# Turning the edge labels of layer 0 by transposing transfers

**Trace summary.** How to read it: one execution, slowest core, us unless ns; L and a number is a source line. 1 busy time by engine, 2 the same in 40 slices (tenths; PEclk the granted TensorE clock), 3 DMA queues, 4 the chain that set the end, 5 groups by cost and what they waited for, 6 DMA issues and landing times.

```text
span 1922.9 us, 45945 instructions
## 1 busy us (share of the span) xinstructions
PE 1877.3 (98%) x16843; PEld 1663.7 (87%) x16843; DVE 1307.5 (68%) x2706; ACT 783.1 (41%) x912; POOL 121.7 (6%) x206
## 2 busy tenths in 40 slices
PE   7589999999999999999999999999999999999999
PEld 4478888888888888888888888888888888888888
DVE  4999999999999999999983332122233555555553
ACT  0777767767777766776750100000001111111111
POOL 0001111111111111111110000000000000000000
PEclk9799999999999999999999999999999999999999
DMA  8589999999999999999985001400000211111111
GB/s 313 218 317 323 333 341 328 338 335 331 330 333 342 336 329 340 329 331 342 329 287 188 1 1 48 153 2 1 1 1 14 61 56 57 57 57 57 57 53 32
DMA packets 127272, 370.41 MB, mean 193 GB/s; under 512 B 12240, under 2 KB 65680, under 8 KB 94448
## 3 DMA queue, kind: packets, MB, share of 16 engines
q1 hardware_dynamic: 126928, 369.31, 54.6%
q0 software_dynamic: 160, 0.20, 0.1%
q10 hardware_dynamic: 128, 0.07, 0.0%
HBM read 327.49 MB, written 41.94 MB: 192 GB/s over the span
## 4 chain that ended last, share of the span: by engine, by line
PE 93%; DVE 1%; ACT 0%; DMA 0%; issue 0%; DVEq 0%; ACTq 0%; SPq 0%
PE bank L991 45%; PE bank L1041 23%; PE bank L1030 23%; PE bank L977 1%; ACT misc L419 0%; DMA aq_d<-misc 0%; DVE misc L626 0%; DVE misc L661 0%; DVE misc L644 0%; DVE misc L656 0%; DVE misc L649 0%; DVE misc L634 0%; DVE parts L676 0%; DVE x L916 0%; DVE misc L662 0%
## 5 line engine op out<-in xcount | busy, mean ns | idle before, releaser
L991 PE MATMUL bank<-z_region,misc 128*128 128x258 f16 x8192 | 915.4, 274 | 6.4 <-DVE misc L661 6.3
L991 PEld LDWEIGHTS bank<-z_region,misc 128*128 128x128 fp8e4 x8192 | 803.2, 98 | 107.8 <-issue 7.6
L419 ACT ACTIVATE misc<-stage_region 128x2048 uint8<-128x2048 f32 x252 | 474.1, 1905 | 109.5 <-DVE misc L649 85.4
L1041 PE MATMUL bank<-stage_region,f_region 128*128 128x256 f16 x4096 | 447.4, 273 | 0.0
L1030 PE MATMUL bank<-y_region,f_region 128*128 128x256 f16 x4096 | 447.3, 273 | 0.0
L1041 PEld LDWEIGHTS bank<-stage_region,f_region 128*128 128x128 fp8e4 x4096 | 400.7, 98 | 46.5
L1030 PEld LDWEIGHTS bank<-y_region,f_region 128*128 128x128 fp8e4 x4096 | 400.8, 98 | 46.4
L626 DVE TENSOR_SCALAR misc<-f_region,nf 128x4096 uint8<-128x4096 f32 x128 | 300.8, 2350 | 5.0 <-DMA f_region<-f_region 4.9
L661 DVE TENSOR_SCALAR misc<-misc 128x512 uint32<-128x512 uint32 x448 | 172.5, 421 | 19.2 <-issue 12.7
L544 ACT ACTIVATE sd<-mv,eps 128x1 f32<-128x1 f32 x64 | 18.8, 294 | 380.3 <-DVE mv L910 380.3
L527 ACT ACTIVATE misc<-bank 128x256 f32<-128x256 f32 x32 | 9.7, 390 | 386.5 <-PE bank L1030 386.5
(11 more groups left out here) (92 smaller groups left out, 907.5 us busy)
## 6 DMA issues: line engine op xcount, KB each, us to landing
stage_region<-in_adj SPq DMA_DIRECT2D x256, 1024.0 KB, 7.5
aq_d<-misc SPq DMA_DIRECT2D x64, 256.0 KB, 3.8
lt_d<-misc SPq DMA_DIRECT2D x64, 256.0 KB, 7.8
z_region<-aq_d SPq DMA_DIRECT2D x16, 1024.0 KB, 8.0
misc<-lt_d SPq DMA_DIRECT2D x64, 256.0 KB, 2.6
z_region<-in_in2T SPq DMA_DIRECT2D x8, 1024.0 KB, 15.9
y_region<-in_x SPq DMA_DIRECT2D x4, 1024.0 KB, 17.5
xt<-in_x SPq DMA_DIRECT2D x64, 64.0 KB, 3.2
```

Source lines behind the costliest of these rows:

```text
L419: act.activation(a[:, SLOT[k], :], stage[:, k, :], ACT.Copy, scale=float(3 << 2 * k)).then_inc(a_ready, 1)
L991: last = pe.matmul(acc(par, m), m_8[:, m, k % 2, i // HL, :, i % HL], z[:, t, m, 0:Z], start=(t == 0), stop=(t == T - 1))
L1041: last = pe.matmul(bank[4 + s][:, 0:2 * C], slab[:, r, t // HL, :, t % HL], z2[:, t, :], start=(t == 0), stop=(t == T - 1))
```

**Starting point.**

| | before |
|---|---|
| time, median of 3 runs (lowest to highest) | 1923.57 us (1923.46 to 1923.59) |
| profiled execution: its time, its span | 1924.66 us, 1922.9 us |
| mean granted TensorE clock | 0.992 of full speed |
| TensorE busy, whole span | 1877.3 us (98%) |
| VectorE busy, whole span | 1307.5 us (68%) |
| ScalarE busy, whole span | 783.1 us (41%) |
| busy from 500 to 900 us (layer 0): TensorE, VectorE, ScalarE | 400.0, 384.1, 283.3 us |
| the same stretch: share of the DMA engines, rate | 0.94, 335 GB/s |

**Task.**

```python
# layer 0
in_fts = inlayer2 @ W1.T
f1 = in_fts @ w2 + b2
f2 = in_fts @ w3 + b3
logits = adj * (f1[:, None] + f2[None, :])
coefs = softmax(leaky_relu(logits, 0.01) - 1e9 * (1 - (adj > 0)), axis=1)
x = layernorm(x + coefs @ x)
# layer 1, with evecs = adj
x_spec = adj.T @ (x * mass[:, None])
x_diffuse = adj @ (diffusion_coefs * x_spec)
out = layernorm(x + x_diffuse)
```

**Patch.** The label is read as 16-bit words. ScalarE issues eight transposing transfers from SBUF to SBUF a row block, each 128x128 words, in the place where it copied out of PSUM; TensorE's transposes, their two banks and the copy are gone. With two bytes in a word in place of four, the order of the nodes changes (HL from 4 to 2), and with it the layout of x, f2 and the eigenvalues. VectorE waits for the landing of all eight, both before the masks and before it writes the next label over the source. SyncE's store of the turned label waits for the landing too, and is issued after the fourth load of adj of a row block, where it was after the third.

```diff
@@ -16,8 +16,9 @@
     T = N // P
     U = 4
     UW = N // U
-    HL = 4
+    HL = 2
     TQ = UW // (P * HL)
+    RQ, QN = P * HL, N // (P * HL)
     UT = UW // P
     BT = 8
     BW = BT * P
...
@@ -95,11 +96,12 @@
         c_w = misc[:, 14336:18432].bitcast(u32).rearrange("p (s j) -> p s j", s=2)
         t_w = misc[:, 18432:20480].bitcast(u32)
         l_w = misc[:, 20480:22528].bitcast(u32)
-        l_f = misc[:, 20480:22528].bitcast(fp32)
+        l_t = misc[:, 20480:22528].bitcast(u16).rearrange("p (t j) -> p t j", t=TQ)
         row_pos, row_neg, wj = [misc[:, b:b + 512].bitcast(fp32).rearrange("p (m t) -> p m t", m=2)
                                 for b in (22528, 23040, 23552)]
         xmean = misc[:, 24064:24576].bitcast(fp32)
         lt = misc[:, 24576:28672].bitcast(u16).rearrange("p (s j) -> p s j", s=2)
+        lt_t = misc[:, 24576:28672].bitcast(u16).rearrange("p (s t j) -> p s t j", s=2, t=TQ)
         lt_w = misc[:, 24576:28672].bitcast(u32).rearrange("p (s j) -> p s j", s=2)
         m_w = misc[:, 28672:36864].bitcast(u32).rearrange("p (m s j) -> p m s j", m=2, s=2)
         m_8 = misc[:, 28672:36864].bitcast(fp8).rearrange("p (m s q i h) -> p m s q i h", m=2, s=2, q=TQ, h=HL)
@@ -109,7 +111,7 @@
         lt4_w = misc[:, 12288:20480].bitcast(u32).rearrange("p (r j) -> p r j", r=RING)
         edge_w = misc[:, 20480:24576].bitcast(u32).rearrange("p (s j) -> p s j", s=2)
 
-        ones, fT, w1s, fQ = prep[0:1, 0:P], prep[0:T, P:2 * P], prep[:, 2 * P:4 * P], prep[0:FC, 4 * P:8 * P]
+        ones, fT, w1s, fQ = prep[0:1, 0:P], prep[0:T, P:2 * P], prep[:, 2 * P:4 * P], prep[0:QN, 4 * P:4 * P + RQ]
         vrep = prep[:, 10 * P:(10 + KE) * P].rearrange("p (k w) -> p k w", k=KE)
         fQ_h = fQ.rearrange("q (p h) -> q p h", h=HL)
         identf = sb("identf", [P, P], fp32)
...
@@ -238,7 +239,7 @@
                 sp.dma_start(x1_d[ib], x1[:, par, :]).then_inc(x1_stored[par], 16)
 
             def store_lt(r, par):
-                sp.wait_ge(lt_ready, r + 1)
+                sp.wait_ge(lt_landed[par], 8 * TQ * (r - par) + 16 * TQ)
                 passed(sp, "sp")
                 sp.dma_start(lt_d[r], lt[:, par, :]).then_inc(lt_stored[par], 16)
 
@@ -247,7 +248,7 @@
                     sp.wait_ge(a_ready, U * r + k + 1)
                     passed(sp, "sp")
                     load_adj(r + 1, CONV[k])
-                    if k == 2 and not first:
+                    if k == 3 and not first:
                         store_lt(r - 1, 1 - par)
                 sp.wait_ge(a_merged, AM * r + AM)
                 passed(sp, "sp")
@@ -266,8 +267,8 @@
                 for par in range(2):
                     row_block(2 * q + par, par, False, False)
             row_block(T - 2, 0, False, False)
+            sp.wait_ge(a_ready, U * T)
             store_lt(T - 2, 0)
-            sp.wait_ge(a_ready, U * T)
             for k in range(RING):
                 sp.wait_ge(aq_stored, 16 * (k + 1) * PI)
                 sp.dma_start(early_b[:, k * PI:(k + 1) * PI, :], aq_half[0, :, k * PI:(k + 1) * PI, :]
@@ -426,12 +427,15 @@
                 act.activation(a[:, SLOT[k], :], stage[:, k, :], ACT.Copy, scale=float(3 << 2 * k)
                                ).then_inc(a_ready, 1)
 
-            def bank_out(r, par, fresh=False):
-                act.wait_ge(transposed, r + 1)
+            def turn(r, par, fresh=False):
+
                 if not fresh:
                     act.wait_ge(masks_ready, U * r - U)
                     act.wait_ge(lt_stored[par], 8 * (r - par))
-                act.activation(lt[:, par, :], tp_u16[par], ACT.Copy).then_inc(lt_ready, 1)
+                act.wait_ge(l_ready, r + 1)
+                passed(act, "act")
+                for t in range(TQ):
+                    act.dma_start(lt_t[:, par, t, :], l_t[:, t, :], transpose=True).then_inc(lt_landed[par], 16)
 
             def sums_out(ib, par, first=False):
 
@@ -463,7 +467,7 @@
                     if last < 1:
                         edge_bytes(ib + 2, k)
                 if last < 2:
-                    bank_out(ib + 1, 1 - par)
+                    turn(ib + 1, 1 - par)
                 if last < 1:
                     edge_bytes(ib + 2, 1)
                 deviation(ib - 1)
@@ -487,7 +491,7 @@
             split_high(3, 1)
             edge_bytes(1, 0)
             split_high(4, 0)
-            bank_out(0, 0, True)
+            turn(0, 0, True)
             edge_bytes(1, 2)
             split_high(4, 1)
             split_high(5, 0)
@@ -500,8 +504,8 @@
             split_high(7, 0)
             table_by_tile(7, 1)
             split_high(7, 1)
-            bank_out(1, 1, True)
             edge_bytes(2, 0)
+            turn(1, 1, True)
             edge_bytes(2, 2)
             edge_bytes(2, 1)
             act.wait_ge(ones_ready, 3)
@@ -648,11 +652,11 @@
                 dve.wait_ge(a_merged, AM * r + 2)
                 dve.tensor_tensor(a_w[:, 1, :], a_w[:, 0, :], a_w[:, 2, :], ALU.bitwise_or).then_inc(a_merged, 1)
 
-            def label(r, fresh=False):
+            def label(r, par, fresh=False):
                 dve.wait_ge(c_step, CS * r + CS)
                 dve.wait_ge(a_merged, AM * r + AM)
                 if not fresh:
-                    dve.wait_ge(transposed, r)
+                    dve.wait_ge(lt_landed[1 - par], 8 * TQ * (r - 1 - (1 - par)) + 16 * TQ)
                 dve.tensor_tensor(l_w, t_w, a_w[:, 1, :], ALU.bitwise_and).then_inc(l_ready, 1)
 
             def bit_to_sign(dst, src, bit):
@@ -663,7 +667,7 @@
 
             def masks(r, k, par, fresh=False):
                 n = U * r + k
-                dve.wait_ge(lt_ready, r + 1)
+                dve.wait_ge(lt_landed[par], 8 * TQ * (r - par) + 16 * TQ)
                 if not fresh:
                     dve.wait_ge(multiplied, n - 1)
                 bit_to_sign(m_w[:, 0, k % 2, :], lt_w[:, par, :], 2 * k + 1)
@@ -728,7 +732,7 @@
                 masks(ib, 2, par)
                 fin_of(2)
                 if last < 2:
-                    label(ib + 1)
+                    label(ib + 1, 1 - par)
                 fin_of(3, 4, 5)
                 masks(ib, 3, par)
                 fin_of(6)
@@ -797,7 +801,7 @@
             merge_all_c(0)
             compare(1, 0)
             table(4, 0)
-            label(0, True)
+            label(0, 0, True)
             table_low(3, 1)
             table_low(4, 0)
             table(4, 1)
@@ -823,7 +827,7 @@
             dve.wait_ge(mean_summed, 1)
             dve.tensor_copy(xmean, bank[2][:, 0:C]).then_inc(mean_ready, 1)
             masks(0, 3, 0)
-            label(1)
+            label(1, 1)
             table_low(7, 0)
             table_low(7, 1)
             masks(1, 0, 1)
@@ -961,21 +965,13 @@
                       ).then_inc(top_spread, 1)
             pe.wait_ge(fT_loaded, 64)
             for h in range(HL):
-                pe.transpose(bank[3][:, h * FC:(h + 1) * FC], fQ_h[:, :, h], identf[0:FC, 0:FC])
+                pe.transpose(bank[3][:, h * QN:(h + 1) * QN], fQ_h[:, :, h], identf[0:QN, 0:QN])
             pe.transpose(bank[3][:, T:2 * T], fT, identf[0:T, 0:T]).then_inc(f_turned, 1)
             for t in range(T):
                 if t % (T // XP) == 0:
                     pe.wait_ge(x_loaded[t // (T // XP)], 16)
                 last = pe.matmul(bank[2][:, 0:C], inv_n, x_all[:, t, :], start=(t == 0), stop=(t == T - 1))
             last.then_inc(mean_summed, 1)
-
-            def transposes(r, par, fresh=False):
-                pe.wait_ge(l_ready, r + 1)
-                if not fresh:
-                    pe.wait_ge(lt_ready, r - 1)
-                for t in range(TQ):
-                    last = pe.transpose(bank[4 + par][:, t * P:(t + 1) * P], l_f[:, t * P:(t + 1) * P], identf[:, :])
-                last.then_inc(transposed, 1)
 
             def products(ib, k, par, fresh, reuse):
                 n = U * ib + k
@@ -994,14 +990,9 @@
 
             def row_block(ib, par, last, reuse):
                 for k in range(U):
-                    if k == 2 and not last:
-                        transposes(ib + 1, 1 - par)
                     products(ib, k, par, False, reuse)
 
-            transposes(0, 0, True)
             for k in range(U):
-                if k == 3:
-                    transposes(1, 1, True)
                 products(0, k, 0, True, False)
             pe.wait_ge(mean_ready, 1)
             row_block(1, 1, False, False)
@@ -1013,7 +1004,6 @@
 
             def group(g, par, first):
                 if first and par == 0:
-                    pe.wait_ge(lt_ready, T)
                     pe.wait_ge(y_step, YST * (T - PI))
                 if first and par == 1:
                     pe.wait_ge(evicted, T)
@@ -1079,7 +1069,7 @@
     n = a["x"].shape[0]
     e0, e1 = a["L1_gnn_evals0"], a["L1_gnn_evals1"]
 
-    node = 512 * (np.arange(n // P) // 4)[None, :] + 4 * np.arange(P)[:, None] + (np.arange(n // P) % 4)[None, :]
```

(16 more changed lines are left out.)

**After the run.** Slower: a run takes 25.3% more time than it did.

| | before | after |
|---|---|---|
| time, median (lowest to highest) | 1923.58 us (1923.46 to 1923.94) | 2410.37 us (2408.74 to 2410.82) |
| ratio, with its 95% interval | | 1.2529 (1.2507 to 1.255) |
| span of the profiled execution | 1922.9 us | 2408.7 us |
| mean granted TensorE clock | 0.992 | 0.912 |
| one row block of layer 0, mean of 30 to 48 | 14.5 us | 22.1 us |

The row block is the distance between the labels' starts: before, 49 of them begin between 202.5 and 899.2 us, after, 31 between 218.9 and 881.9 us. Layer 1 did not change: TensorE's first matmul of it starts at 1024.0 us before and at 1509.8 us after, 485.8 us later, and that is the whole difference of the spans.

A forecast was written before the change was run, and what follows sets the result against it. VectorE, close behind a full TensorE, would stall on the turn: 1.3 + 2.9 + 3.6 = 7.8 us against 5.2 free, making row blocks 16.6 us, 2.1 more; over 62, +130 us, about 2055 us, between 1886 and 2330.

The forecast's parts named there:

- the price of an issue: ScalarE's eight transfers a row block: 0.36 us each, as SyncE's issue took, 2.9 us together.
- a late landing: Turned label lands at least 7.8 us after the label's end, 5.2 us free: VectorE stalls 2.6 to 6.6 us a row block.
- the 8.8 us that the prediction took from the mask to the next label: VectorE's work from a row block's first mask to the next label's end, 8.8 us, within the forecast 16.6 us.
- The 1.3 us until ScalarE is free: After the label's end at 421.39 us ScalarE is busy until 422.65 with adj's bytes: 1.3 us before the issues.
- the 3.6 us that the last transfer was given to land: Landing after the eight issues, taken from a store of the same 256 KB; another store took 7.6 us.
- The other side: Pieces land within 5.2 us of the label, VectorE never waits, transposes saved whole: about 1888 us; chance of faster 0.23.
- the 0.60 us that TensorE was spared: Four transposes a row block removed from TensorE, 0.60 us; times 64 that is 38 us, about 1886 us.

**Why the prediction was wrong.**

The direction was right, slower, and the time was not: it gave 2055 us with a range to 2330, and the kernel takes 2410.37 us. The main cause of the loss is that one transposing transfer takes 1.27 us to issue, time for which the instruction stream of the engine that hands it over is occupied. Eight hold up ScalarE's stream for 10.3 us in each row block, and the next conversion of adj to bytes, VectorE's merge of them, the mask and TensorE stand behind them.

The step that failed is the price of an issue. The prediction took 0.36 us, the issue of a plain store by SyncE, for eight issues 2.9 us. The profile after has 1.265 us (median of 512), eight 10.3 us: 7.4 us too little a row block. Eight plain copies of the same blocks in the same place took 0.62 us an issue, 5.2 us a row block, and the kernel 2184 us; sixteen half-sized transposes took 1.26 us an issue, 20.4 us a row block, and the kernel 3065 us. Going from eight to sixteen, the row block grew from 22.1 to 32.4 us, as much as the issues.

The path was only half seen, and so the right direction is in part luck. The prediction let a late landing stall the mask, and did not ask what ScalarE has to do behind the issues. In the changed kernel no mask waited for a landing from 500 to 1200 us; VectorE waited at the merge, 7.0 us a row block. The row block closes as a ring without the landing: 10.3 us of issue, 1.9 us of conversion, 9.9 us of VectorE's work from the merge at 718.08 us to the label's end at 727.99 us, and 0.1 us before the first issue, 22.2 us where 22.1 are measured. With masks that need no landing the kernel still took 2396 us, 14 us less.

The landing is nevertheless a path of nearly the same length. In the changed kernel the last of the eight landed 11.6 us after the label's end, 1.5 us before the mask started. With the 8.8 us that the prediction took from the mask to the next label, that path alone gives 20.4 us a row block and about 2290 us, an estimate from these rows: with the price of an issue put right, the prediction would still have fallen short by 1.7 us a row block, since ScalarE's path is the longer one. With the issues on SyncE and the masks waiting, VectorE waited 8.6 us a row block for the landing and the kernel took 2500 us. With the issues on SyncE and masks that do not wait it took 2104 us: ScalarE then waited 4.6 us a row block for the store of aq_d, which SyncE issued 2.6 us after its bytes were merged, behind the store of the turned label, and which landed in 5.9 us (4.2 us before).

Two smaller terms. The 1.3 us until ScalarE is free was not there: the first issue began 0.10 us after the label's end, while the conversion before it still ran to 706.63 us. And the 3.6 us that the last transfer was given to land, behind the issues, was too much: it landed 2.4 us after its issue began, 1.2 us after it ended. The median of all, beside the loads of adj, is 4.7 us from the start of the issue. The Trainium skill, "Advanced Engine Details and Errata", section "X-Bar Transpose (TRN2)", says that transpose DMAs are as fast as regular ones. Of the landing the runs show nothing against it, 4.7 us transposed and 5.4 us plain (medians, the plain ones issued at twice the pace); of the issue they do not agree, 1.27 us against 0.62.

The other side, about 1888 us if everything hid, was not to be had either. With the turn taken out of 62 of 64 row blocks the kernel took 1919.5 us. The two turns left cost 15.2 us at the start, where ScalarE prepares the tables, and each later row block gave 0.33 us of the 0.60 us that TensorE was spared, as VectorE was then busy 391.9 of 400 us. The prediction had no term for the start.

The 485.8 us of the change divide by the labels' starts: 15.2 us until the third label, 462.7 us over the 61 row blocks from the third to the last (7.6 us each), 7.9 us from the last label to layer 1.

Contention was no cause that shows in the changed kernel: its loads of adj landed in 5.1 us, where it was 7.5 us before, and its stores sooner too.

**What to carry to other kernels.**

A transfer costs the engine that issues it, in its own order of instructions: price every issue from a row of the same kind of transfer, and where there is none, give the range an upper end for it. Then ask what stands behind the issues on that engine, not only who waits for the data. Before taking work off the busiest engine, look how far below it the next one is: here TensorE was spared 0.60 us a row block, and with nothing put in its place 0.33 us of that were gained.

**What was not expected of the hardware.**

The issue of a transposing transfer has a price per instruction: 1.27 us for 128x128 words of 16 bits and 1.26 us for 64x128, from ScalarE; 1.22 us from SyncE (medians). A plain copy of 128x128 words from SBUF to SBUF took 0.62 us to issue, where the stores and loads of the same kernels take 0.33 to 0.36 us. ScalarE issues such a transfer while the conversion before it still runs: the first began 0.92 us before that one ended.

TensorE's granted clock fell: its mean from 500 to 900 us is 0.85, where it was 1.00 before. Windows of one row block of the kernel after show how (busy time of PE, PEld, DVE, ACT and POOL, then the clock, the DMA share and GB/s):

```profile
719.60:721.60 2.00, 1.92 (x10) 1.36 (x11) 2.00 (x1) 1.11 (x1) 0.00 (x0) 0.50 0.81 332
721.60:723.60 2.00, 2.00 (x11) 1.42 (x10) 1.52 (x6) 1.39 (x5) 0.68 (x1) 0.50 1.02 307
723.60:725.60 2.00, 2.00 (x19) 1.72 (x18) 2.00 (x4) 0.30 (x2) 1.18 (x2) 0.93 0.92 381
725.60:727.60 2.00, 2.00 (x21) 1.78 (x19) 2.00 (x7) 2.00 (x2) 0.00 (x0) 1.00 0.72 262
```

After 4.97 us of idle TensorE came back at 0.50 (1.2 GHz), with 10 to 11 matmuls in a window of 2 us (those that cross its edges included); at 1.00 (2.4 GHz) there are about 21. So the 128 matmuls of that row block took 16.27 us, where 128 of the kernel before took 14.24 us (from 422.19 us). The row block closes as a ring over ScalarE and VectorE in which no instruction waits for TensorE, so this seems to cost nothing here; no run took it away by itself.
